# A gated RWKV block on one core: the factor rows' write ahead of a ring load, and work handed from VectorE to GpSimd

## The chip, the cores and the metric

One core of one Trainium2 chip runs the kernel. The metric is the time of one execution in microseconds (us), lower is better; it is taken as the median of several runs.

## The reference

The input `x` is 16 sequences of 256 tokens with 512 channels, float32. Two gated residual steps follow each other:

```python
x = x + tanh(g_xattn) * wkv(time_decay, time_first, layernorm(x), ctx)
x = x + tanh(g_ffn) * ffn(layernorm(x), W1, W2, W3)

# wkv: a scan over the 256 tokens of each sequence and channel (k = layernorm(x), v = ctx)
y_t = (e1 * aa + e2 * v_t) / (e1 * bb + e2)     # aa, bb: decayed sums of exp(k) v and exp(k)
# ffn: H = 2048
hidden = fwht(silu(x @ W1.T) * (x @ W3.T))      # Walsh-Hadamard transform over the 2048
out = hidden @ W2.T
```

## The kernel before

**Staging.** The 4096 tokens are cut into eight chunks of 512 (two sequences, or batches). A run is the feed-forward of one chunk on TensorE, while the other engines prepare the next chunk ("ahead"): token moments, normalisation, the scan, the residual `x1`, the second normalisation, and its split into a float16 high part and a bfloat16 low part. The first chunk is done in two half runs, `Run(0)` and `Run(1)`; `Run(1)` goes through `ffn`, 16 slots `j` of 128 hidden channels. `Run(2)` to `Run(8)` go through `pairs`, eight pairs `p` of two slots each, where both products use a seven-product scheme (products 1 to 7, Strassen-like) on sums of blocks of `x` and of the weights. Runs 3 to 6 are a hardware loop of two passes with two runs each.

**The weights of the pairs.** `Run(1)` and the first pairs of `Run(2)` compute the sums of W1 and W3 on VectorE (`weight_sums`, then `weight_parts`, which splits them), and SyncE stores them and the plain weights in HBM (`put_sums`, `put_plain`). From then on each pair needs 2 MB of weights, which SyncE loads with `load_pair` (L450) into one of two places of a ring: in pair `p` it issues the load for pair `p + 2`, when TensorE has done product 4 of pair `p`. TensorE waits for `ring_loaded` at the start of each pair.

**The order on SyncE.** SyncE issues its DMAs in program order, waits included. In a steady run: store of the last chunk in pair 1, `load_v` in pair 3, `load_x` and `load_tokens` in pair 4, one `load_pair` per pair. The factor rows (rstd and -mean * rstd of each token, the array `tiny`) are needed along the free dimension, so they go to HBM in single elements (`put_factors`, L461: 2 x 512 numbers) and come back broadcast to 128 partitions (`spread_factors`, L467, 512 KB), which waits for the write's semaphore. `put_factors` waits for `tok_chain`, the small Newton chain that VectorE runs at the start of pair 6 (`tok_moments_of`, L1162 its last link).

**The order on the compute engines.** Each slot of `ffn` makes the gate product (into `pg`), the linear product (into `pl`), `silu` on ScalarE, `hidden_tile` on VectorE (product, then the float16 high part), then `hidden_lo` (the bfloat16 rest), and TensorE adds the slot's down product two slots later. In `ffn` before the change VectorE does `hidden_lo` (L1371) as well as both channel sums (`channel_sum`, L1380 and L1386, each closed by L1389), whose results TensorE turns into mean and variance at fixed places (after both up products of slot 11, and between those of slot 13). In `pairs` GpSimd does the low parts (L1677) and the channel sums (L1633, L1639, L1642). The slots at which the pieces of the next chunk are placed stand in `FIRST_AT`, those of the weight sums in `SUMS_AT` (for `ffn`) and `LATE_SUMS` (for the first pairs). In `pairs`, VectorE joins products with what ScalarE kept (L1487) and multiplies with the `silu` (L1557, L1561, L1570); `over` (L1245, L1249) and `over_last` (L1257) form the quotient of the scan.

Of the kernel before, what the change touches and what calls it, by code (L numbers as in the profile page):

```python
# [17 lines left out]
NB = TOK // T  # L18
# [43 lines left out]
FIRST_AT = dict(tok=2, tok_norm=2, exps=((4, 0), (4, 2), (5, 0), (5, 2)), weigh=6, scan_b=6, den=7, log=7, scan_a=7,  # L62
                num=8, inv=8, over=9, resid=9, mean=(11, 1), centre=10, square=11,
                sum_var=12, var=(13, 0), rsqrt=13, norm=14, next_tok=12)

SUMS_AT = {3: (0,), 5: (1,), 9: (2,), 10: (3,), 11: (4,), 12: (5,), 13: (6,)}
LATE_SUMS = {0: (7,), 1: (8,), 2: (9,), 3: (10, 11), 4: (12, 13), 5: (14, 15)}

BETWEEN = {0: (), 1: (), 2: (9,), 3: (11,), 4: (13,), 5: (15,)}


def flamingo_block(nc, xt_in, x_in, v_in, w1_in, w3_in, w2_in, mats_in, turn, stage, factor_rows, out):
    with ExitStack() as ctx:
# [295 lines left out]
        def _(sp):  # L369
# [39 lines left out]
            def load_tokens(c):  # L409
                sp.dma_start(xt[:, :, :], xt_in[c]).then_inc(xt_loaded, 16)  # L410
# [41 lines left out]

            def put_factors(run):

                sp.wait_ge(tok_chain, run.nth(0, 1) * TOK_STEPS)
                if run.is_front(3):
                    sp.wait_ge(lin, Run(1).tile(5))
                    sp.wait_ge(plain_put[2], 16)
                else:
                    sp.wait_ge(shifted, run.nth_rows(-1, NB))  # L460
                sp.dma_start(factor_rows.rearrange("q (b p) -> p q b", p=P), tiny[:, 2:4, :],  # L461
                             allow_slow_non_contiguous=True).then_inc(factors_put, 16)

            def spread_factors(run):

                sp.wait_ge(factors_put, run.nth_rows(0, 1) * 16)
                sp.dma_start(token_rows.rearrange("p q n -> p (q n)"),  # L467
                             factor_rows.rearrange("q n -> (q n)").partition_broadcast(P)).then_inc(factors_spread, 16)

            def steady(run, more=True, last=False):  # L470
                for p in range(PAIRS):
                    if p == 1:
                        store(run.r - 2, 1 - run.par)
                    if p == 3 and more:
                        load_v(run.r + 1)
                    if p == 4 and more:
                        load_x(run.r + 1)
                        load_tokens(run.r + 1)
                    if run.is_front(2):
                        for n in LATE_SUMS.get(p, ()):  # L480
                            put_sums(n)
                            if n + TRAWS < UNITS:
                                load_again(n + TRAWS)
                    if not last or p + 2 < PAIRS:
                        load_pair(run, p + 2)
                    if p == 5 and more:
                        put_factors(front_of(front_of(run)))
                    if p == 6 and more:
                        spread_factors(front_of(front_of(run)))

# [62 lines left out]
            load_pair(Run(2), 0)  # L553
            put_factors(Run(3))
            spread_factors(Run(3))
# [583 lines left out]
        def _(dve):  # L1139
# [102 lines left out]
            def over(run):  # L1242

                dve.wait_ge(inv_done, run.nth(0, 1))
                dve.tensor_tensor(eb[:, run.rows, 0:T], eb[:, run.rows, 0:T], ea[:, run.rows, 1:ROW],  # L1245
                                  ALU.mult).then_inc(over_done, 1)
                dve.wait_ge(num_done, run.nth(KT - 1, KT))
                for b in run.batches:
                    dve.tensor_tensor(batch_rows(bv, b), batch_rows(bv, b), batch_rows(ea, b),  # L1249
                                      ALU.mult).then_inc(y0_done, 1)  # L1250
                if run.half:
                    over_last(run, run.r)
# [110 lines left out]

            def hidden_lo(run, j):

                if j == 0:
                    dve.wait_ge(hid_lo, Run(0).tile(AHEAD - 1))
                if j >= HBUF:
                    dve.wait_ge(down, run.down(j - HBUF))
                dve.wait_ge(hid_hi, run.tile(j))  # L1370
                dve.tensor_tensor(hl[:, j % HBUF, run.cols(j)], hf[:, j % 2, run.cols(j)],  # L1371
                                  hh[:, j % HBUF, run.cols(j)], ALU.subtract).then_inc(hid_lo, 1)

            def channel_sum(run, which):

                if which == 0:

                    dve.wait_ge(raw_lo, 13)
                    dve.wait_ge(x1_done, run.done)
                    dve.tensor_tensor(psum2[:, :, :], x1[:, run.par, 0:2, :], x1[:, run.par, 2:4, :],  # L1380
                                      ALU.add).then_inc(pair_sum, 1)
                else:
                    dve.wait_ge(squared, run.nth_full(0, 1))
                    dve.wait_ge(stat_mean, run.nth_full(0, 1))
                    sq = ea[:, :, 1:ROW].rearrange("p (b k) t -> p b k t", b=NB)
                    dve.tensor_tensor(psum2[:, :, :].rearrange("p k (b t) -> p b k t", b=NB), sq[:, :, 0:2, :],  # L1386
                                      sq[:, :, 2:4, :], ALU.add).then_inc(pair_sum, 1)
                dve.wait_ge(pair_sum, run.nth_full(which, 2))
                dve.tensor_tensor(psum2[:, 0, :], psum2[:, 0, :], psum2[:, 1, :],  # L1389
                                  ALU.add).then_inc(chan_sum, 1)  # L1390

            def finish(c, par, d, done, count):
# [12 lines left out]
            def weight_sums(n):  # L1405
# [10 lines left out]
                dve.tensor_tensor(b[:, 2:4, 0:P], b[:, 2:4, 0:P], b[:, 2:4, P:], ALU.subtract).then_inc(wsum, 1)  # L1416

            def weight_parts(n):
                if n < 2:
# [11 lines left out]
            def ffn(run):  # L1431

                ahead = Run(2, 1)
                for j in range(SLOTS):
# [14 lines left out]
                    if at(j, "over"):  # L1449
                        over(ahead)  # L1450
                        for b in range(NB):
                            over_last(ahead, b)
                    if j == SLOTS - 1:
                        plain_lo(ahead, 0)
                        sums_lo(ahead, 0)
                    hidden_tile(run, j)
                    hidden_lo(run, j)
                    if at(j, "sum_var"):
                        channel_sum(ahead, 1)
                    if at(j, "resid"):  # L1460
                        residual(ahead, 0)
                        residual(ahead, 1)
                        channel_sum(ahead, 0)
                    if at(j, "centre"):
                        centre(ahead)
                    for n in unit_slot.get(j, ()):
                        unit_lo(n)
                    if at(j, "rsqrt"):
                        var_plus_eps(ahead)
                    for n in SUMS_AT.get(j, ()):  # L1470
                        weight_sums(n)
                        weight_parts(n)
                    if at(j, "next_tok"):
# [3 lines left out]
                    if at(j, "norm"):  # L1477
                        sum_blocks(ahead)
                sums_lo(ahead, 1)
                plain_lo(ahead, 1)  # L1480
# [8 lines left out]
            def pairs(run, front=True, more=True):  # L1489
                ahead = front_of(run)  # L1490
                for p in range(PAIRS):
# [29 lines left out]
                    if run.is_front(2):  # L1521
                        for n in LATE_SUMS.get(p, ()):
                            weight_sums(n)
                            if n not in BETWEEN[p]:
                                weight_parts(n)
                    if begun:
# [18 lines left out]
                    if front and p == 7:  # L1545
                        sums_lo(ahead, 1)
                        plain_lo(ahead, 1)
                    if run.is_front(2):
                        for n in BETWEEN.get(p, ()):
                            weight_parts(n)  # L1550
                    dve.wait_ge(kept6, g * 2 + 2)
# [75 lines left out]
        def _(pool):  # L1627
            def channel_sum(run, which):

                if which == 0:  # L1630
                    pool.wait_ge(x1_done, run.done)
                    wait(pool, stat_var, run.nth_full(-1, 1))
                    pool.tensor_tensor(psum2[:, :, :], x1[:, run.par, 0:2, :], x1[:, run.par, 2:4, :],  # L1633
                                       ALU.add).then_inc(pair_sum, 1)
                else:
# [7 lines left out]
                                   ALU.add).then_inc(chan_sum, 1)  # L1643

            def hidden_lo(run, j):
                if j >= HBUF:
# [9 lines left out]

            def ffn():

                for i in range(11, TILES):
                    tile_clamp(i)  # L1660

            def pairs(run, front=True):
                ahead = front_of(run)
                for p in range(PAIRS):
                    g = run.pair(p)
                    if front and p == 4:
                        channel_sum(ahead, 0)
# [28 lines left out]
            for j in range(2, 4):  # L1696
                hidden_lo(Run(0), j)
            ffn()
            pairs(Run(2, 1, 0))
# [55 lines left out]
```

## Time and profile before

| | |
|---|---|
| median of 3 runs | 1072.73 us (1067.29 to 1073.34) |
| profiled execution | 1073.34 us, span 1071.6 us |
| mean granted TensorE clock | 0.983 |
| TensorE matmul busy | 1001.8 us, 93% |
| VectorE busy | 826.3 us, 77% |
| ScalarE busy | 430.6 us, 40% |
| GpSimd busy | 221.1 us, 21% |
| HBM traffic over the span | 187 GB/s |

The profile is of one execution. Its span runs from the first to the last instruction. PE is TensorE, PEld its weight loads, DVE VectorE, ACT ScalarE, POOL GpSimd, SPq the DMA issues of SyncE. L450 is line 450 of the kernel before. A busy share is an average over stages that differ; the stages here are the start (to about 85 us), `ffn` (to about 209 us), the first paired run (to about 350 us) and six more paired runs of about 118 us.

### The profile page before, as it was taken

What the parts mean: (1) busy time and instruction counts of PE and PEld (TensorE: products, weight loads), DVE (VectorE), ACT (ScalarE), POOL (GpSimd) and SP (SyncE); (2) the same over time, 40 slices, a digit from 0 to 9 for tenths busy, and PEclk for the clock granted to TensorE, in tenths of its full rate; (3) what the DMA queues carried; (4) which work ended last, traced back from release to release, by engine and by line L of the source; (5) the groups of instructions that cost most, each with busy time, mean ns of one, the idle gap of its engine ahead of it and who ended that gap; (6) DMA issues with size and microseconds to landing.
All of it is one profiled execution on the core that took longest, in us unless ns stands there. A gap on an engine that the chain in (4) does not pass through costs nothing.

```text
span 1071.6 us, 18143 instructions
## 1 busy us (share of the span) xinstructions
PE 1001.8 (93%) x6826; PEld 684.3 (64%) x6892; DVE 826.3 (77%) x1364; ACT 430.6 (40%) x720; POOL 221.1 (21%) x164
## 2 busy tenths in 40 slices
PE   5698997988789999999999899999999999999998
PEld 2364443456557776777767576776767677777775
DVE  7847899999999996789758796789759995653334
ACT  6755341335134452454234452454234443432221
POOL 0130000002321233212421033212421133211111
PEclk9989998999899999999999999999999999999999
DMA  9966517645755556255654456355654434434341
GB/s 357 334 258 255 197 40 275 239 174 176 290 222 178 198 185 231 97 178 197 238 195 143 156 195 233 88 174 197 230 204 139 165 150 158 158 142 154 142 154 40
DMA packets 40908, 201.74 MB, mean 188 GB/s; under 512 B 8944, under 2 KB 18288, under 8 KB 29808
## 3 DMA queue, kind: packets, MB, share of 16 engines
q1 hardware_dynamic: 40816, 200.52, 51.8%
q8 instruction: 57, 0.93, 0.4%
q14 instruction: 35, 0.29, 0.1%
HBM read 171.12 MB, written 29.38 MB: 187 GB/s over the span
## 4 chain that ended last, share of the span: by engine, by line
PE 63%; DVE 22%; issue 7%; ACT 3%; DMA 3%; SPq 1%; another core or an unknown queue 0%; DVEq 0%; ACTq 0%
PE pl L730 7%; PE pl L728 7%; PE pl L729 7%; PE po L740 7%; PE po L742 7%; PE pg L728 6%; PE pg L730 6%; PE pg L729 6%; PE po L751 4%; PE po L749 2%; DVE work L1487 2%; DVE eb L1245 1%; DVE x L1394 1%; DVE work L1575 1%; DMA bv<-x_tok 1%
## 5 line engine op out<-in xcount | busy, mean ns | idle before, releaser
L1677 POOL TENSOR_TENSOR work<-work 128x512 bf16<-128x512 f32 x112 | 163.9, 1463 | 744.5 <-DVE work L1575 738.2
L740 PE MATMUL po<-work,w 128*128 128x512 f16 x456 | 173.0, 379 | 1.8 <-DVE x L1394 0.7
L742 PE MATMUL po<-work,w 128*128 128x512 f16 x456 | 172.8, 379 | 0.0
L1042 ACT ACTIVATE work<-work 128x256 f32<-128x256 f32 x168 | 68.6, 416 | 231.6 <-DVE work L1487 231.4
L728 PE MATMUL pg<-wts 128*128 128x256 f16 x448 | 122.5, 273 | 22.6 <-DVE work L1487 21.7
L1487 DVE TENSOR_TENSOR work<-pl,wts 128x256 f32<-128x256 f32 x168 | 65.3, 416 | 80.2 <-PE pl L730 78.8
L729 PE MATMUL pl<-wts 128*128 128x256 bf16 x448 | 122.7, 274 | 0.0
L728 PE MATMUL pl<-wts 128*128 128x256 f16 x448 | 122.7, 274 | 0.0
L730 PE MATMUL pl<-wts 128*128 128x256 f16 x448 | 122.7, 274 | 0.0
L728 PE MATMUL pl<-xn,wts 128*128 128x256 f16 x448 | 122.7, 274 | 0.0
L730 PE MATMUL pl<-xn,wts 128*128 128x256 f16 x448 | 122.6, 274 | 0.0
L729 PE MATMUL pl<-xn,wts 128*128 128x256 bf16 x448 | 122.5, 274 | 0.0
L730 PE MATMUL pg<-wts 128*128 128x256 f16 x448 | 122.5, 273 | 0.0
L729 PE MATMUL pg<-wts 128*128 128x256 bf16 x448 | 122.4, 273 | 0.0
L1575 DVE TENSOR_SCALAR work<-work 128x512 f16<-128x512 f32 x112 | 90.0, 804 | 5.6
L751 PE MATMUL po<-work,w 128*128 128x512 bf16 x228 | 86.4, 379 | 3.0
L1019 ACT COPY wts<-pg 128x512 f32<-128x512 f32 x56 | 32.6, 582 | 127.5 <-PE pg L730 122.8
L740 PEld LDWEIGHTS po<-work,w 128*128 128x128 f16 x456 | 44.6, 98 | 53.4 <-DVE x L1394 10.9
L728 PEld LDWEIGHTS pg<-wts 128*128 128x128 f16 x448 | 43.9, 98 | 45.8 <-DVE work L1487 29.0
L742 PEld LDWEIGHTS po<-work,w 128*128 128x128 bf16 x456 | 44.6, 98 | 39.1
L1487 DVE TENSOR_TENSOR work<-pg,early 128x256 f32<-128x256 f32 x56 | 23.6, 422 | 55.4 <-PE pg L730 54.6
L728 PE MATMUL pg<-xn,wts 128*128 128x256 f16 x224 | 61.7, 275 | 3.9 <-DVE work L1350 2.2
(200 smaller groups left out, 2133.4 us busy)
## 6 DMA issues: line engine op xcount, KB each, us to landing
wts<-up_stage SPq DMA_DIRECT2D x56, 2048.0 KB, 7.9
up_stage<-wts SPq DMA_DIRECT2D x8, 1024.0 KB, 8.0
up_stage<-wts SPq DMA_DIRECT2D x16, 512.0 KB, 3.2
ev<-ctx_t SPq DMA_DIRECT2D x7, 1024.0 KB, 10.1
xin<-x_t SPq DMA_DIRECT2D x7, 1024.0 KB, 7.2
bv<-x_tok SPq DMA_DIRECT2D x7, 1024.0 KB, 9.3
out_t<-x SPq DMA_DIRECT2D x7, 1024.0 KB, 4.4
wts<-w_t SPq DMA_DIRECT2D x11, 512.0 KB, 4.9
```

What stands on the lines that cost most here:

```text
L728: pe.matmul(bank, hi, ah, start=(start and k == 0), stop=False, skip_group_check=True)
L729: pe.matmul(bank, hi, al, start=False, stop=False, skip_group_check=True)
L730: mm = pe.matmul(bank, lo, ah, start=False, stop=(stop and k == 1), skip_group_check=True)
L740: pe.matmul(po[:, d, :], w2h[:, j, d * P:d * P + P], hh[:, b, :], start=start, stop=False, skip_group_check=True)
L742: pe.matmul(po[:, d, :], w2l[:, j, d * P:d * P + P], hh[:, b, :], start=False, stop=False, skip_group_check=True)
L749: pe.matmul(po[:, d, :], w2h[:, j + 1, d * P:d * P + P], hl[:, b + 1, :], start=False, stop=False, skip_group_check=True)
L751: pe.matmul(po[:, d, :], w2h[:, j, d * P:d * P + P], hl[:, b, :], start=False, stop=((p - 1) % PAIRS == PAIRS - 1), skip_group_check=True) ...
L1019: act.copy(early1[:, w, :], chain_fifth[w]).then_inc(kept1, 1)
L1042: act.activation(sg[:, slot, cols], src, ACT.Silu).then_inc(acted, 1)
L1487: dve.tensor_tensor((sg, hf)[w][:, slot, b * T:b * T + T], bank, other, ALU.add).then_inc(joined, 1)
L1575: dve.tensor_scalar(hh[:, 2 * (p % 2) + slot, :], hf[:, slot, :], F16_MAX, -F16_MAX, ALU.min, ALU.max).then_inc(pair_hi, 1)
L1677: pool.tensor_tensor(hl[:, b, :], hf[:, slot, :], hh[:, b, :], ALU.subtract).then_inc(pair_lo, 1)
```

## The change

Four things are changed.

1. On SyncE, `put_factors` and `spread_factors` become one function, which writes the factor rows, waits and broadcasts them. It stands in pair 5, ahead of that pair's late weight sums (in `Run(2)`) and of its `load_pair`. Before, the write stood in pair 5 behind `load_pair`, and the broadcast in pair 6, behind that pair's `load_pair`.
2. In `ffn`, `hidden_lo` of all 16 slots and both channel sums go from VectorE to GpSimd. `centre` moves from slot 10 to slot 11, the sums of weight unit 4 from slot 11 to 10 and of unit 5 from slot 12 to 11. `plain_lo(ahead, 0)` and `sums_lo(ahead, 0)` stand behind the last hidden tile, no longer ahead of it.
3. In all full runs, the product of numerator and inverse (part of `over`) goes from VectorE to GpSimd (`quotient`): slot 8 of `ffn`, pair 2 of `pairs`.
4. In the first paired run all of `weight_parts` follows its `weight_sums` directly; before, those of units 9, 11, 13 and 15 stood between two joins.

```diff
-                num=8, inv=8, over=9, resid=9, mean=(11, 1), centre=10, square=11,
+                num=8, inv=8, quot=8, over=9, resid=9, sum_mean=10, mean=(11, 1), centre=11, square=11,
...
-SUMS_AT = {3: (0,), 5: (1,), 9: (2,), 10: (3,), 11: (4,), 12: (5,), 13: (6,)}
+SUMS_AT = {3: (0,), 5: (1,), 9: (2,), 10: (3, 4), 11: (5,), 13: (6,)}
 LATE_SUMS = {0: (7,), 1: (8,), 2: (9,), 3: (10, 11), 4: (12, 13), 5: (14, 15)}
-
-BETWEEN = {0: (), 1: (), 2: (9,), 3: (11,), 4: (13,), 5: (15,)}
...
-            def put_factors(run):
+            def spread_factors(run):
                 sp.wait_ge(tok_chain, run.nth(0, 1) * TOK_STEPS)
...
                 sp.dma_start(factor_rows.rearrange("q (b p) -> p q b", p=P), tiny[:, 2:4, :],
                              allow_slow_non_contiguous=True).then_inc(factors_put, 16)
-
-            def spread_factors(run):
-
                 sp.wait_ge(factors_put, run.nth_rows(0, 1) * 16)
...
                     if p == 4 and more:
                         load_x(run.r + 1)
                         load_tokens(run.r + 1)
+                    if p == 5 and more:
+                        spread_factors(front_of(front_of(run)))
                     if run.is_front(2):
                         for n in LATE_SUMS.get(p, ()):
                             put_sums(n)
...
                     if not last or p + 2 < PAIRS:
                         load_pair(run, p + 2)
-                    if p == 5 and more:
-                        put_factors(front_of(front_of(run)))
-                    if p == 6 and more:
-                        spread_factors(front_of(front_of(run)))
...
                 dve.tensor_tensor(eb[:, run.rows, 0:T], eb[:, run.rows, 0:T], ea[:, run.rows, 1:ROW],
                                   ALU.mult).then_inc(over_done, 1)
-                dve.wait_ge(num_done, run.nth(KT - 1, KT))
-                for b in run.batches:
-                    dve.tensor_tensor(batch_rows(bv, b), batch_rows(bv, b), batch_rows(ea, b),
+                if run.half:
+                    dve.wait_ge(num_done, run.nth(KT - 1, KT))
+                    dve.tensor_tensor(batch_rows(bv, run.r), batch_rows(bv, run.r), batch_rows(ea, run.r),
                                       ALU.mult).then_inc(y0_done, 1)
...
-                    if j == SLOTS - 1:
-                        plain_lo(ahead, 0)
-                        sums_lo(ahead, 0)
                     hidden_tile(run, j)
-                    hidden_lo(run, j)
-                    if at(j, "sum_var"):
-                        channel_sum(ahead, 1)
+                    for n in unit_slot.get(j, ()):
+                        unit_lo(n)
...
+                plain_lo(ahead, 0)
+                sums_lo(ahead, 0)
                 sums_lo(ahead, 1)
...
                         for n in LATE_SUMS.get(p, ()):
                             weight_sums(n)
-                            if n not in BETWEEN[p]:
-                                weight_parts(n)
...
+            def quotient(run):
+                pool.wait_ge(inv_done, run.nth(0, 1))
+                pool.wait_ge(num_done, run.nth(KT - 1, KT))
+                for b in range(NB):
+                    pool.tensor_tensor(batch_rows(bv, b), batch_rows(bv, b), batch_rows(ea, b),
+                                       ALU.mult).then_inc(y0_done, 1)
...
+            def ffn(run):
+
+                ahead = Run(2, 1)
+                for j in range(SLOTS):
+                    if at(j, "quot"):
+                        quotient(ahead)
+                    if at(j, "sum_mean"):
+                        channel_sum(ahead, 0)
+                    if at(j, "sum_var"):
+                        channel_sum(ahead, 1)
...
+                    hidden_lo(run, j)
...
+                    if front and p == 2:
+                        quotient(ahead)
                     if front and p == 4:
                         channel_sum(ahead, 0)
```

## Rows read from the trace of the kernel before

**Rows 1.** Windows: width, busy PE, PEld, DVE, ACT, POOL (count), clock, DMA share, GB/s.

```profile
116.00:176.00 60.00, 59.72 (x273) 27.26 (x276) 57.66 (x70) 19.71 (x19) 0.00 (x0) 1.00 0.39 141
176.00:184.00 8.00, 0.67 (x1) 0.50 (x2) 7.51 (x12) 1.88 (x2) 0.00 (x0) 0.67 0.70 240
184.00:190.00 6.00, 5.78 (x15) 1.96 (x15) 5.71 (x15) 0.00 (x0) 0.00 (x0) 0.59 0.76 287
...
284.00:286.00 2.00, 1.92 (x10) 1.04 (x10) 1.36 (x3) 0.00 (x0) 0.00 (x0) 0.87 0.93 289
349.00:467.00 118.00, 117.04 (x862) 84.92 (x869) 95.44 (x155) 49.95 (x86) 31.46 (x20) 1.00 0.51 183
```

**Rows 2.** Timeline of SyncE's issues in a steady run: start, us, line, tiles, count.

```profile
541.07 14.67 SPq L450 DMA_DIRECT2D wts<-up_stage  x2
564.64 0.37 SPq L461 DMA_DIRECT2D factor_rows<-tiny  x1
...
576.62 0.32 SPq L467 DMA_DIRECT2D wts<-factor_rows  x1
```

**Rows 3.** Timeline: VectorE's last factor link; TensorE's first product of pair 7, twice.

```profile
564.37 0.16 DVE L1162 SCALAR_TENSOR_TENSOR tiny<-moments,tiny 128x4 f32<-128x4 f32 x1
...
572.16 0.27 PE L728 MATMUL pg<-xn,wts 128*128 128x256 f16 x1
...
336.38 0.27 PE L728 MATMUL pg<-xn,wts 128*128 128x256 f16 x1
```

**Rows 4.** Timeline of SyncE's issues, first paired run.

```profile
328.95 0.37 SPq L461 DMA_DIRECT2D factor_rows<-tiny  x1
...
341.10 0.32 SPq L467 DMA_DIRECT2D wts<-factor_rows  x1
```

**Rows 5.** Timeline of SyncE's issues, in `ffn`, where the two stand together.

```profile
192.06 0.38 SPq L461 DMA_DIRECT2D factor_rows<-tiny  x1
203.28 0.33 SPq L467 DMA_DIRECT2D wts<-factor_rows  x1
```

**Rows 6.** DMA issues of the whole span: count, KB each, median us to landing.

```profile
wts<-up_stage SPq DMA_DIRECT2D x56, 2048.0 KB, 7.9
...
up_stage<-wts SPq DMA_DIRECT2D x16, 512.0 KB, 3.2
```

**Rows 7.** TensorE timeline, first paired run, a restart; in brackets the idle time before.

```profile
279.28 0.40 PE L728 MATMUL pg<-wts 128*128 128x256 f16 x1 [6.19 <-DVE work L1487]
```

**Rows 8.** VectorE timeline in `ffn`: quotient, low part, channel sum.

```profile
146.84 2.35 DVE L1249 TENSOR_TENSOR bv<-bv,ev 128x1024 f32<-128x1024 f32 x2
...
180.72 0.69 DVE L1371 TENSOR_TENSOR work<-work 128x512 bf16<-128x512 f32 x1
181.33 1.22 DVE L1386 TENSOR_TENSOR psum<-ev 128x1024 f32<-128x1024 f32 x1
182.58 0.69 DVE L1389 TENSOR_TENSOR psum<-psum 128x512 f32<-128x512 f32 x1
```

**Rows 9.** Timeline in the paired runs: VectorE operations beside GpSimd's, and one alone.

```profile
638.72 3.31 DVE L1249 TENSOR_TENSOR bv<-bv,ev 128x1024 f32<-128x1024 f32 x2
...
290.27 2.79 POOL L1633 TENSOR_TENSOR psum<-x 128x1024 f32<-128x1024 f32 x1
290.89 2.46 DVE L1414 TENSOR_TENSOR wts<-wts 128x256 f32<-128x256 f32 x1
...
297.46 0.43 DVE L1414 TENSOR_TENSOR wts<-wts 128x256 f32<-128x256 f32 x1
```

**Rows 10.** Timeline at the end of `ffn`: VectorE's low part, ScalarE's last `silu`.

```profile
208.14 1.22 DVE L1342 TENSOR_TENSOR wts<-ev,wts 128x1024 bf16<-128x1024 f32 x1
...
208.60 0.59 ACT L950 ACTIVATE work<-pg 128x512 f32<-128x512 f32 x1
```

**Rows 11.** VectorE timeline, `weight_parts` between two joins.

```profile
299.59 0.68 DVE L1425 TENSOR_SCALAR wts<-wts 128x1024 f16<-128x1024 f32 x1
300.31 1.22 DVE L1428 TENSOR_TENSOR wts<-wts 128x1024 bf16<-128x1024 f32 x1
```

More of the change, by code:

```diff
@@ L553, in _ @@
             load_pair(Run(2), 0)
-            put_factors(Run(3))
             spread_factors(Run(3))
@@ L1362, in hidden_tile @@
                 hidden_hi(run, j)
[L1364 to L1390, printed above, removed]
             def finish(c, par, d, done, count):
@@ L1416, in weight_sums @@
                 dve.tensor_tensor(b[:, 2:4, 0:P], b[:, 2:4, 0:P], b[:, 2:4, P:], ALU.subtract).then_inc(wsum, 1)
-            def weight_parts(n):
                 if n < 2:
@@ L1462, in ffn @@
                         residual(ahead, 1)
-                        channel_sum(ahead, 0)
                     if at(j, "centre"):
                         centre(ahead)
-                    for n in unit_slot.get(j, ()):
-                        unit_lo(n)
                     if at(j, "rsqrt"):
@@ L1523, in pairs @@
                             weight_sums(n)
-                            if n not in BETWEEN[p]:
-                                weight_parts(n)
                     if begun:
@@ L1547, in pairs @@
                         plain_lo(ahead, 1)
-                    if run.is_front(2):
-                        for n in BETWEEN.get(p, ()):
-                            weight_parts(n)
                     dve.wait_ge(kept6, g * 2 + 2)
@@ L1630, in channel_sum @@
                 if which == 0:
+                    if run.is_front(2):
+                        pool.wait_ge(raw_lo, 13)
                     pool.wait_ge(x1_done, run.done)
@@ L1655, in tile_clamp @@
                                    ALU.max).then_inc(w2_clamped, 1)
-            def ffn():
-                for i in range(11, TILES):
-                    tile_clamp(i)
+            def ffn(run):
[7 more added lines that the diff above has]
+                        channel_sum(ahead, 1)
+                    if j == 0:
+                        for i in range(11, 14):
+                            tile_clamp(i)
+                    if j == 1:
+                        tile_clamp(14)
+                        tile_clamp(15)
+                    hidden_lo(run, j)
             def pairs(run, front=True):
@@ L1697, in _ @@
                 hidden_lo(Run(0), j)
-            ffn()
+            ffn(Run(1))
             pairs(Run(2, 1, 0))
```

## The prediction, made before the change was run

> **What bounds the kernel now.** I read the tenths view and the windows first, then SyncE's own timeline, then VectorE and GpSimd. In the paired steady state TensorE is busy 117.04 of 118.00 us [rows 1], so whatever holds TensorE back there comes off the end one for one, and whatever merely relieves VectorE there can give back at most the 0.96 us of a run. In the first-run stage (`ffn`) TensorE is full up to 176 us and then stands still for most of 176 to 184 us [rows 1], because VectorE, busy 57.66 of 60 us there, is late with the second channel sum. So VectorE work counts only at that end of that stage, and again in the first paired run, where VectorE also makes the late weight sums.
>
> **The moved factor write: what it now stands in front of.** SyncE issues in order. Before, pair 5 issued the ring load for pair 7 (second L450 of the first line, 541.07 + 14.67 - 0.32 = 555.42 us), then waited for `tok_chain` and issued the factor write at 564.64; the broadcast that waits for that write went out at 576.62 [rows 2]. After, pair 5 does the whole of `spread_factors` ahead of `load_pair(run, 7)`. `tok_chain` is made by VectorE in pair 6: its last link starts at 564.37 [rows 3], so no issue of SyncE can come before 564.6. The write is 4 KB in single elements; from its issue to the broadcast's issue pass 11.98 us here, 12.15 in the first paired run [rows 4], 11.2 in `ffn`, where SyncE had nothing else to do in between [rows 5]. I take 12.1. That the gap is as long where no ring load was issued in its midst says that the length is the write's own.
>
> Queued behind this wait is the load of 2 MB that pair 7 needs, and TensorE waits for it: it starts pair 7 at 572.16 [rows 3], 7.5 us after the factor write's issue. The load, issued 0.35 us behind the broadcast, lands 7.9 us after its issue when alone [rows 6]; the broadcast's 512 KB, a quarter of its bytes, go ahead of it on the same engines and cost it some 1.3 us less the 0.35 already passed (an estimate from the 7.9), so 8.85. TensorE's stall per run: 12.1 + 0.35 + 8.85 - 7.5 = 13.8 us. Four runs (the four after the first paired one that still have tokens to prepare) give 4 x 13.8 = **55.2 us**. The next load, for pair 8, is issued right behind and has a whole pair of 14.7 us to land. The engines behind TensorE cannot use the gap: they wait for its products.
>
> In the first paired run the late sums of pair 5 are queued behind the broadcast as well: two stores of 512 KB, 3.2 us each alone [rows 6], whose landing `load_pair` waits for. Broadcast at 341.1, both sums landed some 6 us later (0.7 issue + 3.2 + two transfers of about 1.1 ahead), load 7.9: about 355. TensorE wanted it at 336.38 [rows 3]. Stall **18.5 us**. Bounds: 11.2 and 12.2 for the write, and for the load 7.9 (the broadcast costs it nothing) and 9.5, so 12 to 14.5 a run and 16 to 20.
>
> **The clock after each stall.** When TensorE stood still in 176 to 184 us the granted clock fell: 0.67 of 8 us means low for 5.3 us, from 178.7; 0.59 of the next 6 us means low for another 4.9, to 188.9 [rows 1]. It had started again at about 183.3, so it worked 5.6 us at 1.2 GHz instead of 2.4. After the idle 6.19 us before 279.28 [rows 7] it rose at 284.5 (0.87 of 2 us [rows 1]): 5.2 us. Work done at half the clock loses half its time: 2.6 to 2.8 us. Five stalls of 14 to 18 us: 5 x 2.6 = **13 us**, bounds 5 and 14.
>
> **The work handed from VectorE to GpSimd in `ffn`.** After slot 5 VectorE gives up ten `hidden_lo` of 0.61 us (from 180.72 to the next start at 181.33 [rows 8]), two channel sums of 1.25 (181.33 to 182.58) and, for the 512-element half, again 0.61, and the quotient, two products in 2.3 us [rows 8]: 12.1 us. Against that stands what a GpSimd operation does to VectorE. The two quotient products take 2.35 us in `ffn` and 3.31 in the steady state, where GpSimd's second `hidden_lo` runs [rows 8, 9]: 0.96 more. A 256-element subtraction takes 0.43 us alone and 2.46 beside GpSimd's 1024-element sum, started at 290.27 [rows 9]: 2.03 more. So nine of the ten `hidden_lo` (the one before `centre`, which reads PSUM, I leave out) cost 8.6, the quotient 4.1, the two channel sums 2 x (2.03 + 0.96) = 6.0: 18.7 us. VectorE ends 6.6 us later rather than 12.1 earlier. ScalarE's `squares` of slot 11 then wait for a later `centre` and hold the next `silu`. If nothing blocked, the gain would be capped by TensorE: 7.3 us idle plus 2.8 of low clock, 10 in all. I take +5, as not every pair of operations will meet. `plain_lo(0)` and `sums_lo(0)` moved behind tile 15: before, they filled the time until `silu` 15 at 208.60 [rows 10]; now VectorE idles there some 2.3 us and makes them later, while TensorE's pair 0 waits for them: +2. Together **+7**, bounds -8 and +9.
>
> The Trainium skill (SBUF — State Buffer, section "SBUF: two separate sides") says that VectorE and GpSimd take a shared port pair as an exclusive lock for a whole instruction, two-input VectorE operations included. By that rule, which the 0.43 against 2.46 us agrees with, the stage comes out at +7; without it, at -8.
>
> **The weight parts no longer between the joins.** In pairs 2 to 5 of the first paired run `weight_parts`, 0.7 + 1.2 us (299.59 and 300.31 [rows 11]), stood between two joins, where VectorE otherwise waits for TensorE; now it delays the first join. At most 4 x 1.9 = 7.6 us lost; in pairs 2 and 3 another operation remains there. The quotient leaves VectorE in pair 3, 3.3 us. I take **+3**, bounds -3.3 and +7.6.
>
> **The quotient on GpSimd in the steady state.** It starts when the last numerator is done in pair 2 and takes two operations of 2.3 us or more, beside VectorE's last products of that pair, which feed TensorE's next pair. Saving VectorE 3.3 us in pair 3 buys at most the 0.96 us of TensorE's idle time; blocking can cost up to 2.0 a run. I take +0.7 x 5 = **+3.5**, bounds -5 and +10. GpSimd's clamps are only split differently; the write and broadcast of run 3 in `ffn` stay where they were: nothing.
>
> **Sum.** 55.2 + 18.5 + 13.0 + 7 + 3 + 3.5 = 100.2 us on the profiled execution's own 1073.3 us (span 1071.6, and 1.7 around it; the median of the runs is 1072.7): **1173.5 us**, 9% slower.
>
> **Rivals.** (1) GpSimd does not block VectorE much: `ffn` -8, the weight parts 0, the quotient -3, so 1073.3 + 86.7 - 11 = 1149 us. For it: scattered operations show the block, not all. Against: it is there in both sizes. (2) The factor write's round trip is short when nothing stands beside it, say 3 us: stalls of 4.7 x 4 and 9.4 us, clock 7.5, the rest +13.5: 1122.5 us. Against it are the gaps of 11.2 to 12.15.
>
> The Trainium skill (DMA: Bandwidth & Descriptors, section "Anatomy of one DMA") puts the fixed cost of one DMA issued from GpSimd at about 2 us, with a warning that the receipt from HBM can be long. By 2 us the time would be an estimated 1117 us; the gap of 11.2 us with nothing issued in between does not agree, and the trace decides.
>
> (3) The other side: VectorE's relief wins. 16 x 0.61 + 3.7 + 2.3 in `ffn` and 3.3 in each of six paired runs are 35.6 us; if each came off the end and the ring load stayed hidden, 1037.7 us. It decides only while a run's stall is below 35.6 / 5 = 7.1 us. Against it: the 99% of TensorE and the sum of 13.8.
>
> **Chances and range.** Forecast 0.60; (1) 0.24; (2) 0.08; (3) 0.03; longer than 1190 us 0.05. The range takes in the forecast's bounds and (1), 1145 to 1190, and leaves out 0.16. About 1% is what a measurement of this kernel can tell from no change: faster 0.03, same 0.02 (a mix of (2) and (3)), slower 0.95.
>
> **What would show it.** SyncE's timeline: the ring load (L450) for pair 7 right behind the broadcast (L467), 12 us after the write, five times. TensorE: idle of about 14 us before pair 7, four times, and 18 once, put down to a DMA, with a granted clock of 0.5 after each. VectorE: the subtraction and product groups of `ffn` grown to 1.6 to 2.5 us. I am wrong if the write's gap shrinks below 7 us, if TensorE's idle time before pair 7 stays under 3 us, or if the first paired run begins before 205 us.

## The result and the profile after

| | before | after |
|---|---|---|
| median | 1070.01 us (1066.1 to 1073.34, 4 runs) | 1170.52 us (1168.58 to 1173.41, 4 runs) |
| profiled execution, span | 1073.34, 1071.6 us | 1167.54, 1165.7 us |
| granted clock, mean | 0.983 | 0.95 |
| ratio after / before | | 1.094 (1.089 to 1.0996) |

The changed kernel is 9.4% slower, 3 us from the time predicted. Line numbers shift: `load_pair` is now L448, the factor write L459, its broadcast L462, the first product of a pair L720. The page of the changed kernel, parts 1, 4 and 5:

```profile
PE 1018.3 (87%) x6892; PEld 690.5 (59%) x6892; DVE 824.0 (71%) x1330; ACT 430.5 (37%) x720; POOL 278.6 (24%) x198
...
PE 55%; DVE 12%; DMA 9%; issue 5%; ACT 1%; DVEq 0%; SPq 0%; ACTq 0%
...
L720 PE MATMUL pg<-xn,wts 128*128 128x256 f16 x224 | 63.6, 284 | 77.8 <-DMA wts<-up_stage 71.6
```

TensorE falls from 93% to 87% busy, and one group has 71.6 us of idle time ahead of it that ends with a load of weights: the largest piece of the 94.1 us by which the two profiled spans differ. (The medians differ by 100.5; the profile happened to fall on the fastest of the changed kernel's runs and the slowest of the runs of the kernel before.) GpSimd gains 57.5 us of work while VectorE is relieved of 2.3 us only (826.3 before): what it handed over, it lost again, in operations that now take longer beside GpSimd's. Where the 71.6 us lie, on the timeline of TensorE (start, us, idle time before in brackets):

```profile
365.47 0.40 PE L720 MATMUL pg<-xn,wts 128*128 128x256 f16 x1 [18.90 <-DMA wts<-up_stage]
...
498.78 0.39 PE L720 MATMUL pg<-xn,wts 128*128 128x256 f16 x1 [12.50 <-DMA wts<-up_stage]
...
632.47 0.39 PE L720 MATMUL pg<-xn,wts 128*128 128x256 f16 x1 [13.10 <-DMA wts<-up_stage]
```

One in the first paired run and four in steady runs, all at the start of pair 7; the last two, at 770.62 and 905.10 us, are 13.81 and 13.31. SyncE's timeline has their cause, first paired run and then a steady one:

```profile
338.95 0.37 SPq L459 DMA_DIRECT2D factor_rows<-tiny  x1
350.25 0.32 SPq L462 DMA_DIRECT2D wts<-factor_rows  x1
...
478.78 0.37 SPq L459 DMA_DIRECT2D factor_rows<-tiny  x1
489.26 0.33 SPq L462 DMA_DIRECT2D wts<-factor_rows  x1
489.70 38.41 SPq L448 DMA_DIRECT2D wts<-up_stage  x4
```

In [rows 2] the ring load for pair 7 went out 9.2 us ahead of the write; here it goes out 10.9 us behind it. TensorE reaches pair 7 at 498.78 - 12.50 = 486.28, which is 7.50 us after the write, as before. The windows around that restart (columns as in [rows 1]) show what the stall costs beyond itself:

```profile
484.00:498.00 14.00, 2.28 (x14) 1.03 (x11) 8.32 (x13) 1.62 (x3) 2.69 (x2) 0.68 0.57 208
498.00:500.00 2.00, 1.22 (x6) 0.89 (x7) 0.00 (x0) 0.00 (x0) 0.00 (x0) 0.50 1.00 426
500.00:502.00 2.00, 2.00 (x12) 1.41 (x10) 0.00 (x0) 0.45 (x1) 0.00 (x0) 0.50 0.98 418
502.00:504.00 2.00, 2.00 (x14) 1.38 (x13) 0.00 (x0) 0.64 (x2) 0.00 (x0) 0.86 0.17 66
504.00:506.00 2.00, 2.00 (x16) 1.32 (x14) 0.00 (x0) 0.20 (x2) 0.00 (x0) 1.00 0.00 0
506.00:508.00 2.00, 2.00 (x21) 1.80 (x19) 0.12 (x1) 1.72 (x4) 0.00 (x0) 1.00 0.00 0
```

TensorE restarts at a granted clock of 0.50, its 1.2 GHz level, and makes 12 matmuls of 256 columns in 2 us; at 1.00 it makes 21 of them (506 to 508; the windows between also hold larger ones). From one factor write to the next the profiles differ by 22.0, 15.0, 15.3 and 15.9 us, and from the last one to the end by 15.9: 84.1 us over five stalls of 71.6, so 12.5 us are clock and everything else in those runs.

In `ffn` the deficit moved rather than grew. Windows there:

```profile
116.00:176.00 60.00, 54.35 (x249) 24.24 (x247) 58.32 (x58) 16.21 (x16) 17.95 (x10) 0.99 0.37 136
...
176.00:184.00 8.00, 3.10 (x8) 1.18 (x9) 7.79 (x9) 2.40 (x2) 3.49 (x2) 0.50 0.73 301
184.00:190.00 6.00, 6.00 (x25) 2.56 (x24) 5.47 (x22) 1.88 (x2) 1.96 (x2) 0.91 0.93 313
```

TensorE loses 5.4 us up to 176 and gains 2.7 behind it. VectorE is as full as before (58.32 of 60 us) although all low parts of `hidden` have left it. Its own timeline says why, with GpSimd's in between:

```profile
105.95 2.06 DVE L1367 TENSOR_TENSOR wts<-xn,wts 128x1024 bf16<-128x1024 f32 x1
...
140.43 1.72 DVE L1349 TENSOR_SCALAR work<-work 128x512 f16<-128x512 f32 x1
142.07 4.07 DVE L1237 TENSOR_TENSOR eb<-eb,ev 128x2048 f32<-128x2048 f32 x1
```

```profile
139.87 4.12 POOL L1603 TENSOR_TENSOR bv<-bv,ev 128x1024 f32<-128x1024 f32 x2 [2.02 <-DVE bv L1230]
143.95 3.20 POOL L1610 TENSOR_TENSOR work<-work 128x512 bf16<-128x512 f32 x1
```

The `tensor_scalar` (product to float16 high part) that takes 0.43 us alone (L1349 at 135.75) takes 1.72 beside the quotient, the 128x1024 low part 2.06 for 1.22, and GpSimd's own low part 3.20 for 1.20. The centring of the channels, and with it ScalarE's squares, come so late that the squares stand ahead of `silu` 12 and hold it:

```profile
178.44 1.91 ACT L905 ACTIVATE ev<-eb 128x2048 f32<-128x2048 f32 x1 [20.60 <-DVE eb L1283]
180.26 0.58 ACT L942 ACTIVATE work<-pg 128x512 f32<-128x512 f32 x1
```

TensorE stands 9.83 us for that `silu`. Before, a wait of 7.3 us for the second channel sum stood in this place.

### The profile page after: what moved, and what is told of

It reads as the page before. It is cut to its first block, busy times and chain, and to the rows that moved or that the text cites. A ratio compares the mean times of both kernels' runs of the same rounds, so it can differ in the third digit from the quotient of the medians.

```text
span 1165.7 us, 18219 instructions
## 1 busy us (share of the span) xinstructions
PE 1018.3 (87%) x6892; PEld 690.5 (59%) x6892; DVE 824.0 (71%) x1330; ACT 430.5 (37%) x720; POOL 278.6 (24%) x198
## 4 chain that ended last, share of the span: by engine, by line
PE 55%; DVE 12%; DMA 9%; issue 5%; ACT 1%; DVEq 0%; SPq 0%; ACTq 0%
PE pl L720 7%; PE pl L721 7%; PE pl L722 7%; PE po L732 7%; PE po L734 6%; PE pg L720 5%; PE pg L722 5%; PE pg L721 5%; DMA factor_rows<-tiny 5%; DMA wts<-up_stage 4%; PE po L743 2%; PE po L741 2%; DVE work L1512 2%; DVE x L1358 1%; DVE parts L1163 1%
## 5 line engine op out<-in xcount | busy, mean ns | idle before, releaser
L720 PE MATMUL pg<-wts 128*128 128x256 f16 x448 | 124.6, 278 | 22.5 <-DVE work L1443 22.5
L720 PE MATMUL pg<-xn,wts 128*128 128x256 f16 x224 | 63.6, 284 | 77.8 <-DMA wts<-up_stage 71.6
L720 PE MATMUL pl<-xn,wts 128*128 128x256 f16 x448 | 124.4, 278 | 5.7 <-DVE work L1521 5.7
L722 PE MATMUL pg<-wts 128*128 128x256 f16 x448 | 124.8, 279 | 0.0
L722 PE MATMUL pl<-xn,wts 128*128 128x256 f16 x448 | 123.9, 277 | 0.0
L720 PE MATMUL pl<-wts 128*128 128x256 f16 x448 | 123.7, 276 | 0.0
L741 PE MATMUL po<-work,w 128*128 128x512 bf16 x228 | 86.6, 380 | 0.0
L743 PE MATMUL po<-work,w 128*128 128x512 bf16 x228 | 86.4, 379 | 0.0
L1334 DVE TENSOR_TENSOR wts<-ev,wts 128x1024 bf16<-128x1024 f32 x14 | 17.9, 1286 | 87.5 <-ACT wts L937 87.5
L732 PEld LDWEIGHTS po<-work,w 128*128 128x128 f16 x456 | 44.6, 98 | 53.6 <-DVE x L1358 10.9
L720 PEld LDWEIGHTS pg<-xn,wts 128*128 128x128 f16 x224 | 22.6, 101 | 89.9 <-issue 61.1
```

The source lines that it names most:

```text
L720: pe.matmul(bank, hi, ah, start=(start and k == 0), stop=False, skip_group_check=True)
L722: mm = pe.matmul(bank, lo, ah, start=False, stop=(stop and k == 1), skip_group_check=True)
L732: pe.matmul(po[:, d, :], w2h[:, j, d * P:d * P + P], hh[:, b, :], start=start, stop=False, skip_group_check=True)
L741: pe.matmul(po[:, d, :], w2h[:, j + 1, d * P:d * P + P], hl[:, b + 1, :], start=False, stop=False, skip_group_check=True)
L743: pe.matmul(po[:, d, :], w2h[:, j, d * P:d * P + P], hl[:, b, :], start=False, stop=((p - 1) % PAIRS == PAIRS - 1), skip_group_check=True) ...
```

## The experiments

All medians stand against the kernel before as measured on the same chip beside them: 1071.6 us for the first four kernels below, 1071.1 for the two together behind the load and for the last one of all, 1072.5 for the four others. Kernels of different groups are compared by their distance from their own measure of before.

### The order on SyncE, undone and alone

**Undone.** The changed kernel with the order of before:

```diff
-                    if p == 5 and more:
-                        spread_factors(front_of(front_of(run)))
...
                         load_pair(run, p + 2)
+                    if p == 5 and more:
+                        put_factors(front_of(front_of(run)))
+                    if p == 6 and more:
+                        spread_factors(front_of(front_of(run)))
```

> The changed kernel with SyncE's order of before (write in pair 5 behind the ring load, broadcast in pair 6 behind the next). Theory (the round trip of the factor write stands in front of the ring load): all five waits of TensorE for the ring load are gone, and with them five stretches of low clock; what stays is the 10 us by which the changed kernel's first factor write of the paired runs is later (338.95 against 328.95 us). Kernel before plus 10, 1076 to 1086 us. Rival 1 (the handed-over VectorE work is what costs in every run): still 1100 us or more. Rival 2 (the hand-over itself gains and only SyncE's order costs): 1064 us or less.

Measured: 1088.43 us, ratio 1.015 (1.010 to 1.020). No wait of TensorE for weights of the ring is left among the large ones, and four steady stretches, from factor write to factor write, take 118.86, 118.41, 122.69 and 118.39 us against 117.82, 117.87, 122.34 and 118.90 before, 0.4 us a run more. So the five stalls are the order's, and some 17 us are the other parts', more than the 10 that the theory gave them.

**Alone.** The kernel before with the new order only:

```diff
+                    if p == 5 and more:
+                        put_factors(front_of(front_of(run)))
+                        spread_factors(front_of(front_of(run)))
                     if run.is_front(2):
...
                         load_pair(run, p + 2)
-                    if p == 5 and more:
-                        put_factors(front_of(front_of(run)))
-                    if p == 6 and more:
-                        spread_factors(front_of(front_of(run)))
```

> The kernel before with only SyncE's new order. Theory: five stalls, one of 18.5 to 19 us and four of 13 to 14 us, each with 2.5 to 3 us lost to the low clock afterwards: before plus 84, 1150 to 1158 us. Rival (the rest of the change makes the stalls longer, since VectorE is later with the factors relative to TensorE): stalls clearly shorter here, below 11 us each, before plus 65 or less.

Measured: 1151.2 us, ratio 1.074 (1.068 to 1.079). TensorE's waits, in total, times, longest:

```profile
PE pg L727 <- DMA wts<-up_stage: 71.8, 5, 18.5
```

The stalls are those of the whole change to 0.2 us. The order costs 80 us by itself; with the 16.9 of the kernel that has everything else, that is 97 of 100.5 us. The rival (stalls below 11 us each) falls.

### Which part of the order: the write or the wait behind it

**Write ahead, broadcast back in pair 6.** From the changed kernel:

```diff
                     if p == 5 and more:
-                        spread_factors(front_of(front_of(run)))
+                        put_factors(front_of(front_of(run)))
...
                         load_pair(run, p + 2)
+                    if p == 6 and more:
+                        spread_factors(front_of(front_of(run)))
```

> The changed kernel, with the factor write still ahead of the ring load in pair 5, but the wait for it and the broadcast back in pair 6 behind the next ring load. SyncE then waits only for the last link of the factor chain, and issues the ring load 0.4 us behind the write. Rival A (only SyncE's wait for the write's semaphore costs): the load lands 7.9 us after its issue, TensorE stalls 1 us or less per run, 1080 to 1090 us. Rival B (the element-wise write also holds what is queued behind it on the DMA engines until it is done): the load lands some 17 to 18 us after the write, TensorE stalls about 10 us per run and falls to the low clock, 1135 to 1155 us.

Measured: 1156.15 us, ratio 1.079 (1.074 to 1.084). That is rival B, a little above its range. SyncE's timeline has the load 0.48 us behind the write, and TensorE's the next pair 7:

```profile
472.42 0.37 SPq L459 DMA_DIRECT2D factor_rows<-tiny  x1
472.90 5.65 SPq L448 DMA_DIRECT2D wts<-up_stage  x2
```

```profile
489.99 0.39 PE L726 MATMUL pg<-xn,wts 128*128 128x256 f16 x1 [10.07 <-DMA wts<-up_stage]
```

TensorE starts 17.1 us after the load's issue, while a load takes 7.9 us by the median over the span. The wait on the semaphore is gone and 55.3 of the 71.6 us of stalls remain: the write itself holds the load queued behind it, for some 9 us. Taking the wait away gives some 16 us (84.6 above before, for 100.5), keeping the write out of the load's way would give the rest. The trace of the kernel before had this already. Its load for pair 8 at 570.63 us is issued 6 us behind the write of 564.64, with no wait between; the DMA issues from 570.6 to 583.5 us (KB, us to landing) have it at

```profile
wts<-up_stage SPq DMA_DIRECT2D x1, 2048.0 KB, 13.6
```

so 5.7 us late, about what was left of the write when it was issued. There it cost nothing, as the load landed at 584.2 and TensorE starts on it at 587.54. By the Trainium skill (DMA: Bandwidth & Descriptors, section "Queues, rings and completion order") each DMA engine takes the descriptors of a queue in ring order; this run agrees: beside a write that takes 11.5 us to land, the load is late by 9.2.

**The write in pieces of 32 bytes.** The changed kernel, with `factor_rows` written as it lies in `tiny`:

```diff
-                sp.dma_start(factor_rows.rearrange("q (b p) -> p q b", p=P), tiny[:, 2:4, :],
+                sp.dma_start(factor_rows.rearrange("q n -> (q n)").rearrange("(p c) -> p c", p=P),
+                             tiny[:, 2:4, :].rearrange("p q b -> p (q b)")).then_inc(factors_put, 16)
```

> The changed kernel, with the factor write in 128 pieces of 32 bytes where the changed kernel writes 1024 elements of 4 bytes; the rows then come back in the wrong order, so the factors of the tokens are mixed up: the right order is the part of the computation that is left out, the work is the same. Theory in its first form (the 10.5 to 11.3 us of the write come from its single elements): the gap falls to 2 to 4 us, the stalls to 4 to 7 us each, 1105 to 1130 us. Rival (the gap is a fixed cost of any write to HBM and back): unchanged, 1165 to 1175 us.

Measured: 1120.89 us, ratio 1.047 (1.042 to 1.052), 50 us less than the changed kernel. The DMA issues of the whole span (KB, median us to landing), of the changed kernel and of this one:

```profile
factor_rows<-tiny SPq DMA_DIRECT2D x6, 4.0 KB, 10.8
```

```profile
factor_rows<-tiny SPq DMA_DIRECT2D x6, 4.0 KB, 1.6
```

The same 4 KB take 10.8 us as 1024 single numbers and 1.6 as 128 pieces. (The pieces also lie in HBM in another order; the run doesn't separate their number from where they land.) The stalls fall from 71.6 to 23.7 us, not to nothing: the load still cannot go out before `tok_chain` in pair 6.

**The two together, but behind the load.** The kernel before, with `put_factors` and `spread_factors` both in pair 5, behind that pair's `load_pair`:

```diff
                     if p == 5 and more:
                         put_factors(front_of(front_of(run)))
-                    if p == 6 and more:
                         spread_factors(front_of(front_of(run)))
```

> The kernel before, with only SyncE changed: write and broadcast stand together in pair 5 as in the change, but behind that pair's ring load. The ring load of pair 7 is then out some 9 us ahead of the write, as before, and the load that stands behind the broadcast is that of pair 8, which before was issued at about 570 us and now at about 577 and lands about 586; TensorE needs it at about 586.5. My theory (only the place ahead of the load of pair 7 costs): 1070 to 1078 us, ratio 1.00 to 1.005, hardly a DMA wait of TensorE. The rival (the join of write and broadcast costs wherever it stands, as every load behind it comes late): 2 to 5 us a run, five runs, so 1082 to 1098 us, with TensorE waiting for a DMA before the first pair of the next run.

Measured: 1069.2 us, ratio 0.998 (0.996 to 1.001). SyncE's timeline in a steady run:

```profile
549.26 0.32 SPq L450 DMA_DIRECT2D wts<-up_stage  x1
558.49 0.37 SPq L461 DMA_DIRECT2D factor_rows<-tiny  x1
568.84 0.33 SPq L467 DMA_DIRECT2D wts<-factor_rows  x1
569.28 27.38 SPq L450 DMA_DIRECT2D wts<-up_stage  x3
```

Joining write, wait and broadcast costs nothing that shows. The load for pair 8 is now the one that waits for the write, and it has the time. Of the new order only the place ahead of the load for pair 7 costs.

### The weight parts, alone

```diff
-BETWEEN = {0: (), 1: (), 2: (9,), 3: (11,), 4: (13,), 5: (15,)}
+BETWEEN = {0: (), 1: (), 2: (), 3: (), 4: (), 5: ()}
```

> The kernel before, with the weight parts of units 9, 11, 13 and 15 right behind their sums, ahead of the joins, as in the changed kernel; nothing else. Theory (VectorE then idles between the joins while TensorE, which waited longer, works at the low clock): 2 to 3.5 us in each of pairs 3, 4 and 5 of the first paired run, 8 to 11 us in all, 1078 to 1083 us. Rival (the order is hidden, and the changed kernel's first paired run is longer for the quotient on GpSimd): within 3 us of the kernel before.

Measured: 1083.06 us, ratio 1.011 (1.007 to 1.016). Its ring loads in pairs 3 to 6 are issued at 262.20, 286.23, 307.21 and 329.12 us, so 24.0, 21.0 and 21.9 apart, against 20.9, 18.4 and 17.7 before. TensorE in pairs 3 and 4:

```profile
281.60 0.40 PE L728 MATMUL pg<-wts 128*128 128x256 f16 x1 [7.70 <-DVE work L1487]
...
303.06 0.40 PE L728 MATMUL pg<-wts 128*128 128x256 f16 x1 [4.27 <-DVE work L1487]
```

Windows of pair 4 (columns as in [rows 1]), this kernel and then the one before:

```profile
300.00:320.00 20.00, 15.86 (x108) 11.16 (x108) 16.03 (x23) 5.25 (x9) 5.31 (x4) 0.91 0.53 197
```

```profile
300.00:320.00 20.00, 17.12 (x130) 12.59 (x129) 18.78 (x27) 5.99 (x12) 5.72 (x4) 1.00 0.48 182
```

The parts lie on the path now, as in the changed kernel, and VectorE idles where they used to lie: it is 16.03 us busy for 18.78. The longer gap of TensorE also brings a fall of the clock that pair 4 did not have. From the factor write of `ffn` to that of the first paired run pass 147.5 us against 136.9 before, and 148.7 with the whole change. The rival (the quotient makes that run longer) falls: the quotient is not in this kernel.

### GpSimd's new work, by parts

**The low parts of `ffn`.** The kernel before, with `hidden_lo` of all 16 slots on GpSimd:

```diff
                     hidden_tile(run, j)
-                    hidden_lo(run, j)
...
-            def ffn():
+            def ffn(run):
...
+                for j in range(16):
...
+                    hidden_lo(run, j)
```

> The kernel before with the low part of all 16 slots of the first-run stage on GpSimd, nothing else. Theory (a GpSimd operation blocks VectorE's next operation for 0.96 us, and the subtraction took VectorE 0.61): from tile 5 on VectorE gets 2 to 4 us later, which the start of the stage (3 us earlier) gives back: within 3 us of before. Rival (no block, VectorE is relieved by 0.61 us a slot): 6 us gained from tile 5 on, and 3 before it, 1060 to 1063 us.

Measured: 1070.47 us, ratio 0.999 (0.996 to 1.001). Part 1 of its page:

```profile
PE 1005.7 (94%) x6892; PEld 684.7 (64%) x6892; DVE 826.3 (77%) x1348; ACT 430.6 (40%) x720; POOL 244.0 (23%) x180
```

VectorE has 16 operations fewer, 12 of 0.69 and 4 of 0.43 us or 10.0 us together, and is busy for 826.3 us, as before. Up to the factor write of the first paired run, where the moved work lies, it is 285.3 us against 285.0 before: blocking gives back the whole relief. The same operation, blocked or not, on its timeline:

```profile
162.24 1.23 DVE L1403 TENSOR_TENSOR wts<-xn,wts 128x1024 bf16<-128x1024 f32 x1
...
168.55 2.06 DVE L1403 TENSOR_TENSOR wts<-xn,wts 128x1024 bf16<-128x1024 f32 x1
```

GpSimd's low part runs from 168.32 to 169.52 us, across the start of the second. By the Trainium skill (SBUF — State Buffer, section "SBUF: two separate sides") the pair of ports that the two share is locked for a whole instruction; the 0.83 us more agree. A lock would also explain why a handed-over operation returns about what it saved.

**Only slots 0 to 4** of them, to see whether an earlier stage gains what a later one loses:

```diff
                     hidden_tile(run, j)
-                    hidden_lo(run, j)
+                    if j >= 5:
+                        hidden_lo(run, j)
```

> The kernel before with the low part of slots 0 to 4 only on GpSimd. VectorE waits for TensorE ahead of tile 5, so a block there has cover: 2 to 3.5 us gained, 1066 to 1069 us. Rival (the earlier start of the changed kernel's tile 5 is chance between executions): no change.

Measured: 1074.24 us, ratio 1.002 (1.000 to 1.004). The 2 to 3.5 us expected did not come; no gain is to be found there.

**The quotient alone** on GpSimd, in `ffn` behind its clamps, where it waits for the last numerator, and in pair 2 of `pairs`:

```diff
             def ffn():
...
+                quotient(Run(2, 1))
...
+                    if front and p == 2:
+                        quotient(ahead)
```

> The kernel before with only the product of numerator and inverse on GpSimd, in the first-run stage and in pair 2 of the six paired runs. Theory (two products of 2.0 us of block each in the first-run stage, some 0.4 us a run in the steady state, and 2 us given back in the first paired run): 1 to 4 us slower. Rival (VectorE is relieved of 2.3 to 3.3 us each time): 3 to 6 us faster.

Measured: 1074.57 us, ratio 1.003 (1.000 to 1.006), at most a few us slower and no gain. In `ffn` VectorE's low part takes 2.29 us at 139.79 beside it, for 0.69.

**Order and weight parts both undone**, so that the work handed to GpSimd and the moved pieces around it are what is left of the change. From the kernel with the order undone (its edit stands above), the weight parts as before:

```diff
+BETWEEN = {0: (), 1: (), 2: (9,), 3: (11,), 4: (13,), 5: (15,)}
...
+                    if run.is_front(2):
+                        for n in BETWEEN.get(p, ()):
+                            weight_parts(n)
```

> The changed kernel with two of its four parts undone: SyncE has the order of before and the weight parts stand between the joins again. What is left is the work of ffn handed to GpSimd and the quotient on GpSimd. By the parts measured alone (low parts 0, quotient 2.8 us, weight parts 11.5 us, and the kernel without the new SyncE order 1088.4) it comes to 1088.4 - 11.5 = 1077 us, 1073 to 1080, and the first paired run's three gaps of 4 to 6 us in TensorE's work are shorter. A rival: the later end of ffn's centre and squares under GpSimd's work is what costs, and the weight parts hardly add to it once that is there; then it stays at 1083 to 1088 us.

Measured: 1076.59 us, ratio 1.005 (1.003 to 1.008). Against its own measure of before it is 5.5 us slower, the kernel with only the order undone 16.9: the weight parts are worth 11.4 us inside the changed kernel, about as by themselves. What is left is 5.5 us, though TensorE's wait of 9.83 us for `silu` 12 is there in full (at 183.66 us): that wait took the place of the 7.3 us for the channel sum.

## Why the prediction was right, and which terms were mis-sized

The path was right: the write and the wait stand ahead of pair 7's load, TensorE stalls five times and restarts at the low clock. That the total (1173.5 predicted, 1170.5 measured) comes within 3 us is partly luck. The order's three terms (stalls and clock) were 86.7 and the order alone measures 80; all the rest was 13.5 and measures 16.9, with the weight parts far too small and the work on GpSimd too large.

- **The steady stalls**, predicted 13.8 each, are 12.5, 13.1, 13.8 and 13.3. The write's gap was 10.5 to 11.3 us, not 12.1. With the order unchanged it is 10.0 to 13.6 us in the paired runs of the kernels here, and it goes with the chip: 10.0 to 11.2 on one, 11.6 to 12.1 on another, 11.9 to 13.6 on a third; why is not known. On the second of them it is 10.8 to 11.6 with the new order, where no load is issued in its midst, so the 12.1 had something of that load in it. The load of pair 7 took 9.1 us from its issue for an assumed 8.85. The step behind the sum is too narrow in one thing: it has the load wait because SyncE waits for the write to land, and the run without that wait shows the write holding the load on the queue as well, with 55.3 us of stalls left. The sum is the same either way in the changed kernel. **The first paired run's stall**, predicted 18.5, is 18.9.
- **The clock term**, 13.0 predicted: 84.1 - 71.6 = 12.5 us, with the quotient's share in it. The kernel with the order alone has no such share: the same sum over its profile is 83.1 - 71.8 = 11.3 us. Inside the bounds of 5 to 14.
- **The weight parts** were the step that failed most: +3 taken, 10.6 measured from write to write, 10.5 by the medians (12 by the ratio, 7 to 17 with its interval), 11.4 inside the changed kernel: above the upper bound of 7.6 each time, though the interval alone touches it. The bound counted VectorE's delay (4 x 1.9 us) and left out what the delay does to TensorE: it idles 4.27 and 4.88 us in pairs 4 and 5, where it idled at most 2.8, falls to the lower clock, and so delivers its products later; VectorE waits for them where the parts had been (2.58 us at 305.90 in pair 4 and 2.57 at 326.64 in pair 5, for 0.36 before at 302.23).
- **The work on GpSimd**, +7 in `ffn` and +3.5 for the quotient in the steady runs, so 10.5 together, measures 5.5. In `ffn` itself the profiles give about 4 of the 7: the five kernels with the whole hand-over start pair 0 at 210.0 to 215.6 us, 212.5 in the mean, the four with `ffn` as before at 205.4 to 210.4, 208.7 in the mean. The low parts cost nothing by themselves (ratio 0.999), the quotient some 2 to 3 us by its median and ratio, with an interval that reaches zero. The blocking is there (2.06 for 1.22 us, 1.72 for 0.43), but for the low parts it amounts to the 10.0 us that left VectorE and hardly more, where I had taken it to outweigh them. That the squares would come late and hold the next `silu` was foreseen, without a size; it is 9.83 us, and it took the place of the 7.3 us for the channel sum. The channel sums on GpSimd were not tried alone.
- **The quotient in the steady runs**, +0.7 a run, is 0.4 between two profiles, and not shown: four steady stretches last 476.9 us before and 478.3 to 478.9 in the three kernels with the quotient and the order of before, but 478.1 and 480.7 in the two kernels with only low parts of `ffn` moved, which change nothing there. The bound of 10 us for all runs was not reached.
- **The rivals.** (1), that GpSimd would hardly block and `ffn` gain 8 us, fell with the low parts' ratio of 0.999. (2), a short write, would have given 1122.5 us; the write was long, but a kernel in which it is short comes to 1120.9, so the sum behind that rival came near, with two errors that offset each other: its stalls are 23.7 us for 28.2, the rest of the change 16.9 for 13.5. The fixed cost of about 2 us of one DMA issued from GpSimd in the Trainium skill (DMA: Bandwidth & Descriptors, section "Anatomy of one DMA") is near the 1.6 us of that write, which SyncE issues, and far from the 10.8 of the single elements. (3), a gain from VectorE's relief, shows nowhere: neither kernel with low parts moved, nor that with the quotient, is faster than before beyond its interval. The range's lower part was guarded against (1) alone and was not needed.
- The sign by which I wanted to be found wrong, a first paired run that begins before 205 us, did not come: `silu` 15 ended near 207 and pair 0 started at 211.92.

The parts, each in the kernel that has it alone or that lacks it: order 80, weight parts some 11, the work on GpSimd 5.5. That is 97 of 100.5 us. The last 3 us are no more than the intervals of these ratios leave open, and were not followed.

## What to carry to other kernels

Before a DMA is moved up in an in-order queue, look at when the value it waits for is made, and list what then stands behind it: both its wait and its own duration are paid by the next load, and the load's slack (here 7.5 us after the write) is all that covers them; joined behind that load, the same three instructions cost nothing. A write of single numbers to HBM is to be looked up in the trace and not counted by its bytes: here 4 KB held the queue for longer than a load of 2 MB takes. And small VectorE work that sits between two waits is free only there: moved ahead of the wait it cost more than its own duration here (10 to 12 us for 7.6), because it delayed TensorE, whose restart at the low clock delayed VectorE again.

## What the runs showed of the hardware

- The write of 1024 single float32 numbers to HBM takes 10.8 us to land, as 128 pieces of 32 bytes 1.6 us; the 4 KB are the same.
- A 2 MB load issued 0.48 us behind it on the same queue, with no wait between them, reached TensorE 17.1 us after its issue, for 7.9 us otherwise. In the kernel before, a load issued 6 us behind such a write took 13.6 us to land.
- A `tensor_scalar` of VectorE with one input from SBUF, float32 to float16, grows beside GpSimd's work too: 1.72 us for 0.43.
- The time from the single-element write's issue to that of the broadcast that waits for it moves between kernels that issue both in the same way, in their paired runs from 10.0 us at the least to 13.6 at the most. It goes with the chip, without a known cause.
- VectorE's busy time did not fall when 16 of its operations (10.0 us) were moved to GpSimd: 826.3 us with and without them.
